# Graph network kernel: the destinations spread to all partitions as 16-bit instead of 32-bit integers

## The diff under test

The destinations are loaded once into SBUF, converted to 16-bit integers by VectorE in the first table's phase, and stored to a tensor in memory. In both edge stages `dstb` is a 16-bit tile, loaded from that tensor; the comparison reads it beside the 32-bit `g["dst"]`. `dstx` stays as it was.

```diff
--- before.py
+++ after.py
@@ -8,6 +8,7 @@
 F32 = mybir.dt.float32
 I32 = mybir.dt.int32
 U32 = mybir.dt.uint32
+I16 = mybir.dt.int16
 BF16 = mybir.dt.bfloat16
 ALU = mybir.AluOpType
 ACT = mybir.ActivationFunctionType
@@ -248,6 +249,7 @@
             sp.dma_start(parts_of["attr"][:, :, :], io["attr"].rearrange("f (p k) -> p f k", p=P)).then_inc(g["attr"], 16)
             sp.dma_start(parts_of["w"][:, :], io["enc_w"]).then_inc(g["attr"], 16)
             sp.dma_start(parts_of["ids"][:, :], io["ids"]).then_inc(g["attr"], 16)
+            sp.dma_start(parts_of["dst"][:, :], io["dst_row"].rearrange("o (p k) -> (o p) k", p=P)).then_inc(g["attr"], 16)
             sp.wait_ge(s_clear, 2)
             sp.dma_start(xs.rearrange("(t p) w -> p t w", p=P),
                          clear[:, None, :].to_broadcast([P, ST, RW])).then_inc(g["cleared"], 16)
@@ -292,6 +294,7 @@
         per_store = 1 if dtable is None else 2
         if layer == 0:
             attr, w, first_dst, ids = (parts_of[n] for n in ("attr", "w", "first", "ids"))
+            dst_short = ph.sb("dst_short", [P, EW], I16)
             left, parts = ph.sb("left", [P, 3, EW]), ph.sb("parts", [P, SPLIT, 3, EW], BF16)
             always = ph.sb("always", [P, EW], BF16)
             w_left, w_parts = ph.sb("w_left", [4, D]), ph.sb("w_parts", [4, SPLIT, D], BF16)
@@ -324,7 +327,8 @@
                     store(sp, r - 1)
             store(sp, rel - 1)
             if layer == 0:
-                sp.wait_ge(s_split, 2 * (2 * SPLIT - 1) + 1)
+                sp.wait_ge(s_split, 2 * (2 * SPLIT - 1) + 2)
+                sp.dma_start(g["dst_short"].rearrange("o (p k) -> (o p) k", p=P), dst_short[:, :]).then_inc(g["split"], 16)
                 for a in range(SPLIT):
                     for b in range(SPLIT):
                         at = (a * SPLIT + b) * 3
@@ -334,7 +338,7 @@
                     at = 3 * SPLIT * SPLIT + b
                     sp.dma_start(attr_parts[at:at + 1, :].rearrange("f (p k) -> p f k", p=P), always[:, None, :]).then_inc(g["split"], 16)
                     sp.dma_start(g["enc_w"][at:at + 1, :], w_parts[3:4, b, :]).then_inc(g["split"], 16)
-                sp.wait_ge(g["split"], 16 * SPLIT_LOADS)
+                sp.wait_ge(g["split"], 16 * (SPLIT_LOADS + 1))
                 sp.wait_ge(g["cleared"], 16)
             for k in range(NB):
                 sp.wait_ge(s_saved[k], 16 * per_store * (rel + 1))
@@ -356,8 +360,9 @@
                     v.tensor_copy(wt[:, r % 2, a, MSG:ROW], pa[:, a, H:2 * H]).then_inc(s_wt, 1)
             if layer == 0:
                 v.memset(always[:, :], 1.0).then_inc(s_split, 1)
-                v.wait_ge(g["attr"], 48)
-                steps = 1
+                v.wait_ge(g["attr"], 64)
+                v.tensor_copy(dst_short[:, :], parts_of["dst"][:, :]).then_inc(s_split, 1)
+                steps = 2
                 for n in range(SPLIT):
                     v.tensor_copy(parts[:, n, :, :], (left if n else attr)[:, :, :]).then_inc(s_split, 1)
                     v.tensor_copy(w_parts[:, n, :], (w_left if n else w)[:, :]).then_inc(s_split, 1)
@@ -429,7 +434,7 @@
         maxima = [ph.sb(f"maxima{b}", [EP, GT, H]) for b in range(2)]
         O = [ph.sb(f"out{b}", [EP, GT, ROW]) for b in range(2)]
         same = [ph.sb(f"same{b}", [EP, GT, EP]) for b in range(2)]
-        dstb = [ph.sb(f"dstb{b}", [EP, GT, EP], I32) for b in range(2)]
+        dstb = [ph.sb(f"dstb{b}", [EP, GT, EP], I16) for b in range(2)]
         dstx = [ph.sb(f"dstx{b}", [GT * H, EP], I32) for b in range(2)]
         pen = ph.sb("pen", [GT * H, EP + 1])
         fwd = ph.sb("fwd", [GT * H, EP])
@@ -481,7 +486,7 @@
 
         def load_chunk(sp, n, b):
             sp.dma_start(dstb[b][:, :, :].rearrange("p c e -> p (c e)"),
-                         io["dst_row"][:, bass.ds(n * GE, GE)].partition_broadcast(EP)).then_inc(s_chunk[b], 16)
+                         g["dst_short"][:, bass.ds(n * GE, GE)].partition_broadcast(EP)).then_inc(s_chunk[b], 16)
             sp.dma_start(dstx[b][:, :], io["dst_x"][n]).then_inc(s_chunk[b], 16)
             if encoded:
                 sp.dma_start(attr[b][:, :], attr_parts[:, bass.ds(n * GE, GE)]).then_inc(s_chunk[b], 16)
@@ -2602,6 +2607,7 @@
         g["cleared"] = ctx.enter_context(nc.semaphore("cleared"))
         g["split"] = ctx.enter_context(nc.semaphore("split"))
         g["enc_w"] = sb("enc_w", [ENC_K, D], BF16)
+        g["dst_short"] = nc.dram_tensor("dst_short", [1, EPAD + 2 * GE], I16).ap()
         attr_parts = nc.dram_tensor("attr_parts", [ENC_K, EPAD + 2 * GE], BF16).ap()
 
 
@@ -2611,7 +2617,8 @@
         with ExitStack() as part:
             clear = sb("clear", [P, RW], to=part)
             parts_of = {"attr": sb("attr", [P, 3, EW], to=part), "w": sb("enc_w_in", [4, D], to=part),
-                        "first": sb("first_dst", [P, ET], to=part), "ids": sb("node_ids", [P, NT], to=part)}
+                        "first": sb("first_dst", [P, ET], to=part), "ids": sb("node_ids", [P, NT], to=part),
+                        "dst": sb("dst_in", [P, EW], I32, to=part)}
             edge_prep(nc, io, g, clear, xs, parts_of, [(X[:, :, :], io["x"].rearrange("(t p) f -> p t f", p=P)), (iota8[:, :], io["iota"][:, 0:R].partition_broadcast(P))])
             HT = sb("HT_g0", [P, HALF, NP], to=part)
             norm(nc, "norm0", X, XN, HT, g["ident"])
```

## What the kernel has to compute

```python
h = (x @ W.T).reshape(n, H, D)                    # H = 8 heads, D = 32
alpha = einsum('ehd,hd->eh', h[src], a_src) + einsum('ehd,hd->eh', h[dst], a_dst)
enc = relu(edge_attr @ edge_W.T + edge_b).reshape(-1, H, D)
alpha = leaky_relu(alpha + sum(enc * h[dst], -1), 0.2)
ex = exp(alpha - segment_max(alpha, dst)[dst])
attn = ex / maximum(segment_sum(ex, dst)[dst], 1e-10)
out = segment_sum(h[src] * attn[..., None], dst)
```

## Where the time went without the edit

| what | before |
|---|---|
| measured time, median of 3 (lowest to highest) | 5278.07 us (5274.88 to 5280.3) |
| profiled execution: its own time, its span | 5279.13 us, 5277.3 us |
| busy, share of the span: PE, DVE, ACT, POOL | 78%, 45%, 30%, 35% |
| DMA: bytes, mean rate over the span | 947.80 MB, 180 GB/s |
| first and last comparison (`same`), both stages | 1482.9 us, 4557.2 us |
| `dstb` loads: count, size, median time to landing | 104, 512.0 KB, 6.5 us |

### Profiler output for the unedited kernel

One profiled execution on the slowest core, in us unless ns is written; L12 is line 12 of the kernel. 1 busy time (PEld: TensorE's weight loads), 2 busy tenths in 40 slices (PEclk: granted clock), 3 DMA queues, 4 the chain that ended last, 5 costly groups with the idle time before them and its releaser, 6 DMA issues. The chain is left out here.

```text
span 5277.3 us, 61403 instructions
## 1 busy us (share of the span) xinstructions
PE 4110.5 (78%) x18636; PEld 3202.1 (61%) x18636; DVE 2393.5 (45%) x5179; ACT 1605.0 (30%) x3884; POOL 1831.8 (35%) x1861
## 2 busy tenths in 40 slices
PE   4869898998957675529996966399999566469998
PEld 3657686777734443319985732289888344337776
DVE  5733646435279996720003057322222566463333
ACT  2424343443334443114432320011111233213333
POOL 0067777777400001031110077777777100200000
PEclk8989899999977776659997989655555788779999
DMA  5046767676889999039974544344445999810000
GB/s 177 10 135 220 230 209 232 219 233 217 173 275 341 340 341 280 12 129 345 345 290 142 164 109 109 105 118 112 115 113 113 253 319 320 257 62 0 0 0 24
DMA packets 773830, 947.80 MB, mean 180 GB/s; under 512 B 190557, under 2 KB 704738, under 8 KB 766138
## 3 DMA queue, kind: packets, MB, share of 16 engines
q1 hardware_dynamic: 683634, 738.20, 43.5%
q0 software_dynamic: 81504, 196.85, 14.8%
q10 hardware_dynamic: 8496, 10.24, 0.6%
HBM read 599.63 MB, written 346.75 MB: 179 GB/s over the span
## 5 line engine op out<-in xcount | busy, mean ns | idle before, releaser
L541 PE MATMUL edges_ps_p_o<-edges_msg,edges_same 128*128 128x264 f32 x1600 | 553.2, 515 | 23.9 <-ACT edges_out L582 23.7
L541 PEld LDWEIGHTS edges_ps_p_o<-edges_msg,edges_same 128*128 128x128 f32 x1600 | 403.9, 261 | 154.7 <-ACT edges_out L582 39.3
L987 POOL DMA_INDIRECT mix_gathered<-table,idx_dst x416 | 420.6, 1011 | 139.4 <-issue 126.1
L987 POOL DMA_INDIRECT mix_gathered<-table,idx_src x416 | 415.9, 1000 | 135.7 <-issue 126.4
L731 POOL MEMSET combine_tab<- 128x6600 f32 x2 | 11.2, 5598 | 1127.0 <-POOLq L76 1127.0
L2269 PEld LDWEIGHTS tqueries_ps_y<-kv,tqueries_qq 128*128 128x128 f32 x1600 | 364.0, 333 | 15.7 <-issue 15.6
L2269 PE MATMUL tqueries_ps_y<-kv,tqueries_qq 128*128 128x33 f32 x1600 | 370.3, 397 | 0.0
L1111 PE MATMUL mix_ps_d<-mix_w,mix_hid 128*128 128x256 f32 x1600 | 362.8, 381 | 0.0
L1094 PE MATMUL mix_ps_u<-HT_m,mix_w 128*128 128x384 f32 (+1 forms) x1280 | 353.5, 435 | 0.0
L582 ACT ACTIVATE edges_out<-edges_ps_p_o 128x264 f32<-128x264 f32 x800 | 299.7, 391 | 160.1 <-PE edges_ps_p_o L541 142.9
L2406 DVE TENSOR_TENSOR tqueries_qq<-tqueries_ps_j,XN 128x512 f32<-128x512 f32 x200 | 137.9, 690 | 437.4 <-PE tqueries_ps_j L2255 436.1
(11 more groups left out here) (390 smaller groups left out, 7786.1 us busy)
## 6 DMA issues: line engine op xcount, KB each, us to landing
moe_w<-in_moe_blob SPq DMA_DIRECT2D x56, 2182.0 KB, 9.4
edges_rows_src<-src_rows SPq DMA_DIRECT2D x104, 1088.0 KB, 6.6
sums<-edges_out SPq DMA_DIRECT2D x100, 1088.0 KB, 7.4
src_rows<-mix_gathered SPq DMA_DIRECT2D x52, 1088.0 KB, 5.3
dst_rows<-mix_gathered SPq DMA_DIRECT2D x52, 1088.0 KB, 5.2
edges_rows_dst<-dst_rows SPq DMA_DIRECT2D x52, 1088.0 KB, 8.8
edges_dstb<-in_dst_row SPq DMA_DIRECT2D x104, 512.0 KB, 6.5
src_rows<-tqueries_gathered SPq DMA_DIRECT2D x35, 1088.0 KB
```

Of the source, the lines that this page charges most:

```text
L541: pe.matmul(p_o[0:EP, c % SLOTS_O, 0:MSG], same[b][:, c, :], msg[b][:, c, :], start=True, stop=True).then_inc(s_sum, 1)
L987: pool.indirect_dma_start(got_rows[side][n % 2][:, c, :], None, table, bass.IndirectOffsetOnAxis(ap=g[name][:, at:at + 1], axis=0)).then_i ...
```

## A guess before measuring

The prediction took VectorE to bound the first edge stage and the DMA queue the second. From 5278 us, less 35 us saved, plus 2 us of added work, it forecast 5245 us, range 5232 to 5266.

## Measured

The edit hardly moved the run time (-0.35%).

The changed kernel takes 5266.4 us (median of 11 runs, 5257.31 to 5271.36) against 5284.91 us for the kernel before in the same series (11 runs, 5274.88 to 5295.5): a ratio of 0.9965, with a 95% interval of 0.9956 to 0.9975. It is faster by 18.5 us, about half of what was forecast. The three runs that the forecast started from (5278 us) are among the 11, whose median lies 6.8 us higher. The profiled execution has a span of 5268.8 us, with 920.86 MB moved instead of 947.80 MB.

A forecast was written before the change was run, and what follows sets the result against it.

The forecast's parts named there:

- the first stage is bound by VectorE, the second by the queue: Edge stages: VectorE busy 90.99 of 100 us in the first, which gains 0 to 3 us; DMA queue pushes back in the second.
- 262144 bytes at the stage's 319 GB/s are 0.82 us, 0.6 to 0.8 with some fixed cost per packet, 29 to 39 us in all: Second edge stage, load of `dstb`: time goes with bytes, so halving saves 0.6 to 0.8 us per group over 49 groups.
- The rival in which packets set the pace and nothing is saved: Second edge stage: the queue pays per packet, not per byte; time stays near 5279 us; chance 0.09 of within 0.2%.
- the comparison stays at 1226 ns: Comparison with `dstb` in the edge stages: one operand is still 32-bit, so its 1226 ns should stay.
- the preparation costs 1 to 2 us: First table's phase: a load, a copy to 16-bit (about 0.5 us) and a 106 KB store, paid once, 1 to 2 us together.

## Looking back

### Why the prediction had the stage right and the price wrong

**The main cause: the queue doesn't charge the spread load at the mean rate of its bytes.** The second edge stage is paced by its transfers, and halving the spread load took 0.30 us off each group (8.78 to 8.48 us), 14.5 us in 49 groups. With the stage's transfers run alone, with no compute, a group took 8.89 us with the 32-bit load and 8.59 with the 16-bit one: the same 0.3 us. Without any spread load it took 6.89 us. So halving removed 0.31 of the load's 2.0 us; 1.7 us are left at half the bytes.

The forecast was 5245 us, 5232 to 5266; measured were 5266.4 us. As a difference that is 18.5 us against 33. The kernel before measured 6.8 us above the 5278 us that the sum started from, which pushed the time up, and the measured gain holds 4 us that the stages don't show, which pulled it down; so part of the nearness to the range is luck, and the step below is judged by the group.

- *Forecast: the first stage is bound by VectorE, the second by the queue.* Right. The first stage's group went from 11.67 to 11.65 us although its rate fell from 341 to 317 GB/s. In the second, transfers alone take as long as the stage.
- *Forecast: 262144 bytes at the stage's 319 GB/s are 0.82 us, 0.6 to 0.8 with some fixed cost per packet, 29 to 39 us in all.* This is the step that failed. The term measured 0.30 us, 14.5 us. The forecast took the mean rate as fixed; it fell with the bytes, from 319 to 300 GB/s. The packets of a group kept each of the 16 DMA engines for 0.55 us less (9.26 to 8.71 us), but the engines' share fell too, from 105.5% to 102.7%, so that only 0.30 us came off. Put as a rate, the removed bytes went at 262144 bytes in 0.31 us, 846 GB/s, far above any mean rate in these stages. The price of the 16-bit load, 1.70 us, splits across the kernels with transfers alone into about 0.36 us for 128 packets of 256 bytes from rows of their own, 0.73 us more when all read one row, and 0.58 us for going from 256 to 2048 bytes per packet (1.67 us together); the next 2048 bytes cost 0.23 to 0.31. The same kind of group differed by up to 0.09 us between these kernels.
- *The rival in which packets set the pace and nothing is saved.* Not so either: cutting the 16-bit load into four times as many packets cost 0.06 us per group, no more than repeats of one kind differ by. What small packets cost is seen elsewhere: with the 8 numbers per destination in 128 packets of 256 bytes instead of 1024 of 32, the same bytes (but in an order that the output doesn't allow for), the kernel took 0.989 of the time of the kernel before, against 0.9965 for the change alone. The Trainium skill, DMA: Bandwidth & Descriptors, section Specifications, names 512 bytes as the least transfer for full rate; the run agrees for 32 bytes, and the two kinds of spread load with packets of 512 and of 2048 bytes, at 8.65 and 8.59 us per group, do as well.
- *SyncE's order as the true limit.* A rival found afterwards: SyncE issues the small load that VectorE waits for behind the spread load. With the two exchanged VectorE waited for the spread load instead, 2.1 us in 36 groups, the group grew from 8.48 to 8.88 us and the ratio to 1.0012. So the wait goes with the load that is issued last into a full queue; it is no time that a better order gives back.
- *Forecast: the comparison stays at 1226 ns, and the preparation costs 1 to 2 us.* The first is right: 1225 ns. The second fits as far as the traces tell: the mixer's loads start 0.9 us later in the profiled run, and at 0.2 us earlier to 1.5 us later in three others.

The measured 18.5 us are 4 us more than the stages show. Single runs of one kernel range over 14 to 21 us, so this isn't followed. Also open: why one row read by all partitions costs 0.73 to 0.87 us more, why the queue is filled less after bytes are taken from long packets, and why the exchanged order costs 0.40 us. For the one row a trace narrows it: with packets of 256 bytes the packets of a group took 7.76 us from one row and 7.75 us from rows of their own, so the extra time is engines with less under way. Another tensor served for the rows of their own, so its place in memory may have a part in this.

### What to carry to other kernels

Where a queue sets the pace, don't price removed bytes at the stage's mean rate: run the stage's transfers alone, with the transfer whole, halved and left out, and take the difference. Here halving was worth 0.31 us of the 2.0 us that the load costs. A full queue and a wait for a load tell that transfers bind, not which of their properties does. In this stage packets of 32 bytes (1.06 to 1.17 us per group) and a load that reads one row for all partitions (0.73 to 0.87 us) weighed more than half of the load's bytes (0.31 us).

### What the runs showed that was not expected

- 128 packets that all read one row cost 0.73 to 0.87 us per load more than 128 packets of the same size from rows of their own, at 256, 2048 and 4096 bytes.
- 1024 packets of 32 bytes cost 1.06 to 1.17 us per group more than 128 of 256 bytes with the same bytes (8.57 against 7.51 and 8.59 against 7.42 us alone); in the stage it was 0.76 us, and VectorE's waits for TensorE grew there from 21.5 to 38.6 us in 350 us.
- Four times as many packets, of 512 bytes instead of 2048, cost 0.06 us per group, no more than repeats of one kind differ by.
- Halving the bytes of 128 packets took 0.55 us of packet time off each DMA engine per group, but 0.30 us off the group.
- Exchanging two loads next to each other in one queue made a group 0.40 us longer.
